# Cross-attention readout: the padded context in pieces of 128, 128, 128, 128, 128 and 112 rows instead of six of 125

## The diff under test

The host pads the context with two zero rows to 752, and the kernel takes it in rows 0 to 127, 128 to 255, and so on; the last piece has 112 rows. The probabilities get 16 columns more, set to zero once, so that all six transposes read 128 columns. The number of pieces, loads, splits, transposes and matmuls is the same.

```diff
-MC, MS = 6, M // 6
 MH = -(-M // 4) * 2
 MP = 2 * MH
+MC = -(-MP // P)
+MPP = MC * P
...
+        rows_of = lambda m: slice(0, min(P, MP - m * P))
-        ctx_raw = sb("ctx_raw", [MS, CXR, D])
-        cx = sb("cx", [MS, MC, 2, D], F32R)
+        ctx_raw = sb("ctx_raw", [P, CXR, D])
+        cx = sb("cx", [P, MC, 2, D], F32R)
-        prob = sb("prob", [TS, 2, MP])
-        pT = sb("pT", [MS, 2, MC, TS], F32R)
+        prob = sb("prob", [TS, 2, MPP])
+        pT = sb("pT", [P, 2, MC, TS], F32R)
...
-                    sp.dma_start(ctx_raw[:, m % CXR, :], dram["ctx"][bass.ds(b, 1), m].rearrange("o p d -> p (o d)")).then_inc(cx_in[m % CXR], 16)
+                    sp.dma_start(ctx_raw[rows_of(m), m % CXR, :],
+                                 dram["ctx"][bass.ds(b, 1), m * P:min((m + 1) * P, MP)].rearrange("o p d -> p (o d)")).then_inc(cx_in[m % CXR], 16)
...
+            nc.gpsimd.memset(prob[:, :, MP:MPP], 0.0).then_inc(pad_ready, 1)
...
+                    wait(pe, pad_ready, 2)
                     for m in range(MC):
-                        last = nc.tensor.transpose(ps_t[0][0:MS, m // 3, (m % 3) * TS:(m % 3 + 1) * TS],
-                                                   prob[:, tm1.par, m * MS:(m + 1) * MS], keep["ident"][0:TS, 0:TS])
+                        last = nc.tensor.transpose(ps_t[0][:, m // 3, (m % 3) * TS:(m % 3 + 1) * TS],
+                                                   prob[:, tm1.par, m * P:(m + 1) * P], keep["ident"][0:TS, 0:TS])
...
-                                last = nc.tensor.matmul(ps_r[0:TS, h, :], pT[:, u, m, :], cx[:, m, v, h * 512:(h + 1) * 512],
+                                last = nc.tensor.matmul(ps_r[0:TS, h, :], pT[rows_of(m), u, m, :], cx[rows_of(m), m, v, h * 512:(h + 1) * 512],
                                                         start=(m == 0 and i == 0), stop=(m == MC - 1 and i == 2))
...
-                    nc.scalar.activation(cx[:, m, 0, :], ctx_raw[:, m % CXR, :], ACT.Copy).then_inc(cx_hi, 1)
+                    nc.scalar.activation(cx[rows_of(m), m, 0, :], ctx_raw[rows_of(m), m % CXR, :], ACT.Copy).then_inc(cx_hi, 1)
...
-                    nc.scalar.activation(prob[:, t.par, :], prob[:, t.par, :], ACT.Exp, bias=low[:, t.par:t.par + 1],
+                    nc.scalar.activation(prob[:, t.par, 0:MP], prob[:, t.par, 0:MP], ACT.Exp, bias=low[:, t.par:t.par + 1],
...
-        "ctx": a["ctx_2048"].reshape(B, MC, MS, D),
+        "ctx": np.pad(a["ctx_2048"], ((0, 0), (0, MP - M), (0, 0))),
```

More of the change, by code:

```diff
@@ L485, in step @@
                     nc.scalar.activation(pT[:, 0].rearrange("p (a b) t -> p a (b t)", a=2),
-                                         ps_t[0][0:MS, :, 0:3 * TS], ACT.Copy).then_inc(pT_hi, 1)
+                                         ps_t[0][:, :, 0:3 * TS], ACT.Copy).then_inc(pT_hi, 1)
                 if t1 is not None:
@@ L535, in cx_low @@
                     wait(dve, cx_hi, b * MC + (m + 1))
-                    nc.vector.tensor_sub(cx[:, m, 1, :], ctx_raw[:, m % CXR, :], cx[:, m, 0, :].bitcast(F32)).then_inc(cx_lo, 1)
+                    rows = rows_of(m)
+                    nc.vector.tensor_sub(cx[rows, m, 1, :], ctx_raw[rows, m % CXR, :], cx[rows, m, 0, :].bitcast(F32)).then_inc(cx_lo, 1)
             def step(at):
@@ L561, in step @@
                     wait(dve, pT_hi, tm1.count())
-                    nc.vector.tensor_tensor(pT[:, 1].rearrange("p (a b) t -> p a (b t)", a=2), ps_t[0][0:MS, :, 0:3 * TS],
+                    nc.vector.tensor_tensor(pT[:, 1].rearrange("p (a b) t -> p a (b t)", a=2), ps_t[0][:, :, 0:3 * TS],
                                             pT[:, 0].rearrange("p (a b) t -> p a (b t)", a=2).bitcast(F32), ALU.subtract).then_inc(pT_lo, 1)
@@ L575, in step @@
                     wait_alone(dve, pT_done, t.count() - 2, passed["dve"])
-                    nc.vector.tensor_tensor_reduce(out=prob[:, t.par, :].rearrange("p (a m) -> p a m", a=2),
+                    nc.vector.tensor_tensor_reduce(out=prob[:, t.par, 0:MP].rearrange("p (a m) -> p a m", a=2),
                                                    in0=ps_s[0:TS, :, 0:MH], in1=bias[:].rearrange("p (a m) -> p a m", a=2),
```

## The program it belongs to

```python
# x (8, 224, 1024), ctx_2048 (8, 750, 1024), mask_BxS2_bk0 (8, 750)
def xattn(h, ctx, mask):
    scores = einsum('bsd,bmd->bsm', h, ctx) / sqrt(1024)
    scores = where(mask[:, None, :], scores, -1e30)
    attn = softmax(scores)
    readout = einsum('bsm,bmd->bsd', attn, ctx)
    return where(any(mask, axis=-1)[:, None, None], readout, 0)

x = x + xattn(layernorm(x), ctx_2048, mask_BxS2_bk0)
x = x + ffn(layernorm(x), ...)
# ffn: rmsnorm, causal self attention of 16 heads that modulates a gated MLP of width 4096
```

## The kernel as it stood

| | |
|---|---|
| time, median of 3 | 2885.24 us (2884.33 to 2887.07) |
| profiled execution: its time / its span | 2882.41 us / 2880.8 us |
| PE busy, share of the span | 2768.4 us, 96% |
| PE, DVE, ACT busy, 200 to 400 us | 178.6, 139.8, 107.3 us of 200 |
| granted TensorE clock, 200:300, 300:400, 560:600 | 0.93, 0.95, 1.00 |
| share of the 16 DMA engines, 200:400 / 560:600 | 0.70 / 0.12 |
| granted clock, 332:336, 336:340, 340:344, 344:348 | 1.00, 0.71, 0.86, 1.00 |

### Its profile

One profiled execution on the slowest core, in us unless ns is written; L12 is line 12 of the kernel. 1 busy time (PEld: TensorE's weight loads), 2 busy tenths in 40 slices (PEclk: granted clock), 3 DMA queues, 4 the chain that ended last, 5 costly groups with the idle time before them and its releaser, 6 DMA issues.

```text
span 2880.8 us, 39635 instructions
## 1 busy us (share of the span) xinstructions
PE 2768.4 (96%) x14104; PEld 2462.6 (85%) x14104; DVE 1360.8 (47%) x2644; ACT 858.0 (30%) x1615; POOL 327.5 (11%) x220
## 2 busy tenths in 40 slices
PE   6798996999999999999999999999999999999999
PEld 4687885899889888888888888888888888888887
DVE  4676763677777533333333433343333333333333
ACT  3554552566566411111111111111121111111120
POOL 0000101110000111111111111101111111111110
PEclk8899997999999999999999999999999999999999
DMA  6667765510000212111111112143111111111111
GB/s 241 209 217 213 227 207 185 158 43 22 23 23 22 104 60 67 52 44 59 52 59 52 45 58 66 52 176 129 56 59 52 44 59 54 64 44 54 57 59 59
DMA packets 86377, 254.33 MB, mean 88 GB/s; under 512 B 9200, under 2 KB 29600, under 8 KB 85888
## 3 DMA queue, kind: packets, MB, share of 16 engines
q1 hardware_dynamic: 80640, 227.31, 24.4%
q0 software_dynamic: 5632, 25.69, 2.5%
HBM read 219.15 MB, written 33.82 MB: 88 GB/s over the span
## 4 chain that ended last, share of the span: by engine, by line
PE 66%; issue 0%; DVE 0%
PE ps_g L1076 22%; PE ps_u L1085 22%; PE ps_d L1100 21%; PE ps_g L1064 1%; PE ps_d L1056 0%; DVE out_acc L1165 0%
## 5 line engine op out<-in xcount | busy, mean ns | idle before, releaser
L1076 PE MATMUL ps_g<-z_first,w 128*128 128x448 f32 x3072 | 647.8, 366 | 1.5 <-PEq L674 1.5
L1085 PE MATMUL ps_u<-z_first,w 128*128 128x448 f32 x3072 | 646.1, 365 | 0.0
L1076 PEld LDWEIGHTS ps_g<-z_first,w 128*128 128x128 f32 x3072 | 578.6, 188 | 51.5 <-issue 1.6
L1100 PE MATMUL ps_d<-wd,hid 128*128 128x512 f32 x2688 | 617.5, 390 | 4.1 <-issue 4.1
L1085 PEld LDWEIGHTS ps_u<-z_first,w 128*128 128x128 f32 x3072 | 576.4, 188 | 48.9
L1100 PEld LDWEIGHTS ps_d<-wd,hid 128*128 128x128 f32 x2688 | 505.6, 188 | 109.6 <-issue 4.7
L657 POOL TENSOR_TENSOR w_raw<-w_raw,ln 128x1024 f32<-128x1024 f32 x146 | 277.9, 1907 | 1947.3 <-DMA w_raw<-in_w_in 1618.3
L1152 DVE TENSOR_TENSOR prod<-gate,ps_u 128x448 f32<-128x448 f32 x128 | 79.5, 621 | 855.7 <-PE ps_u L1085 854.0
L1165 DVE TENSOR_TENSOR out_acc<-ps_d,out_acc 128x512 f32<-128x512 f32 x448 | 309.6, 691 | 271.2 <-PE ps_d L1100 271.2
L1122 ACT ACTIVATE gate<-ps_g 128x448 f32<-128x448 f32 x128 | 69.5, 543 | 935.0 <-PE ps_g L1064 935.0
L1127 ACT ACTIVATE hid<-prod 128x448 fp32r<-128x448 f32 x128 | 74.0, 578 | 573.0 <-DVE prod L1152 573.0
(11 more groups left out here) (134 smaller groups left out, 2486.8 us busy)
## 6 DMA issues: line engine op xcount, KB each, us to landing
w_raw<-in_w_in SPq DMA_DIRECT2D x65, 512.0 KB, 3.3
w_raw<-in_w_up SPq DMA_DIRECT2D x65, 512.0 KB, 4.5
wd_raw<-in_w_down SPq DMA_DIRECT2D x65, 512.0 KB, 3.3
ctT_raw<-in_ctxT SPq DMA_DIRECT2D x64, 375.0 KB, 10.8
ctx_raw<-in_ctx SPq DMA_DIRECT2D x48, 500.0 KB
zT_dram<-zT POOLq DMA_DIRECT2D x16, 896.0 KB, 5.5
xa<-in_x SPq DMA_DIRECT2D x16, 448.0 KB, 14.6
xb<-in_x SPq DMA_DIRECT2D x16, 448.0 KB, 11.6
```

Of the source, the lines that this page charges most:

```text
L1076: nc.tensor.matmul(ps_g[b][:, 0:BW], gu[:, k % 2, 0, u, c, :], z(v, c), start=(c == 0 and i == 0), stop=False)
L1085: last = nc.tensor.matmul(ps_u[b][:, 0:BW], gu[:, k % 2, 1, u, c, :], z(v, c), start=(c == 0 and i == 0), stop=(c == DC - 1 and i == 2))
L1100: last = nc.tensor.matmul(ps_d[(k // 2 * ADDS + at) % 4][:], hid[:, k + g, u, j * P:(j + 1) * P], wd[:, k + g, v, h * 512:(h + 1) * 512], ...
```

## On the chip

The kernel now needs 1.4% less time.

| | before | after |
|---|---|---|
| time, median | 2886.15 us (4 runs, 2884.33 to 2887.88) | 2845.73 us (4 runs, 2844.15 to 2851.95) |
| span of the profiled execution | 2880.8 us | 2843.9 us |
| TensorE busy in it | 2768.4 us | 2756.5 us |
| so TensorE idle in it | 112.4 us | 87.4 us |

The ratio of after to before is 0.9861, with a 95% interval from 0.9849 to 0.9874: 40 us faster. In the profiled executions 36.9 us are gone, 25.0 us of idle time and 11.9 us of busy time with the same 14104 matmuls. All of it was won before the self attention: its first matmul of the keys starts at 488.95 us before and at 450.01 us after, and from there to the end the kernel takes 2 us longer than it did.

What follows compares the result with a forecast made beforehand. TensorE was taken as the limit, idle in the changed stage of about 500 us only in odd-tile gaps. Gains of 35 + 5 + 11 = 51 us, less 7 us for new waits, gave 2841 us, range 2826 to 2864.

Steps and rivals of the forecast that it cites:

- The gap in the odd steps: TensorE's wait in odd tiles for the transposed probabilities closes: 35.2 us over eight waits, plus 5 of 9.2 us in the first batch.
- The collision of the zT store with the next context on all sixteen engines: Way to no gain: transfers still crowd one stretch, the fifth piece lands no earlier, 2886 us; chance of within 0.2%: 0.05.
- The explanation by ScalarE's order: ScalarE copies the probabilities' high part late, as two context pieces come first; it sat 5.40 us waiting for the second's load.
- The slow clock behind the gaps: Behind each gap the same 36 matmuls took 10.14 instead of 8.56 us; closing gaps saves 1.6 us x 7 = 11 us.
- What was taken off: 7 us, an estimate, subtracted from the gain for waits that appear elsewhere when batches come closer.
- TensorE has no idle time in the other steps: Inside the changed stage, TensorE has no idle time in even tiles, only one gap in each odd tile.
- The rows: Instructions and matmuls keep their number, 3 more rows each cost them nothing, and bytes grow by 0.3%.

## Review

### Why the prediction came out as it did

**The cause.** A load of 125 rows ran on five of the sixteen DMA engines, one of 128 rows runs on all of them. That, and nothing on TensorE, made the kernel 40 us faster (ratio 0.9861, 0.9849 to 0.9874). The kernel before with each piece of 125 rows fetched as 112 and 13 rows took 2838.8 us, and the changed kernel with its pieces fetched as 125 and 3 rows took 2889.4 us, where the kernel before took 2887.2 us beside them. The trace of the kernel before had it in one line: with context loads alone in flight, the queue held 31.9% of the sixteen engines, five sixteenths being 31.3%, at 130 GB/s. With pieces of 128 rows it held 100.9%, at 399 GB/s.

The Trainium skill, "DMA: Bandwidth & Descriptors", section "Why a DMA increments its semaphore by 16 and not by 1", states that the number of engines is the largest up to 16 that divides the slowest dimension of both sides of a transfer. Worked out from that rule it is 5 for 125 rows, 7 for 119, and 16 for 128 and 112. The traces agree, with 31.9% for 125 rows, 44.3% for 119 and 100.9% for 128.

**The gap in the odd steps: right.** In every second step TensorE waited for the transposed probabilities, and the prediction read that ScalarE was late with them because it waited first for a context piece. These waits fell from 44.4 us to 6.1 us: 31.0 us in the steady part and 7.3 us in the first batch, for which 35.2 and 5 had been counted. Of the 35.2, the 4.2 us of the last tile never hung on a load; the row of waits mixes them, and its eight waits should have been looked at singly. The collision of the zT store with the next context on all sixteen engines, named as the way to no gain, did not show: the stores landed 5.3 us after their issue, 5.5 us in the kernel before.

**The explanation by ScalarE's order: too narrow.** It was read as if the late piece harmed only what stands behind it on ScalarE. With the slow loads kept and the copy put ahead of the two pieces, the kernel took 2885.5 us beside 2887.2 us, no gain (0.9988 to 1.0008). The wait moved to the readout, which needs the last piece (10.3 us), to the scores, which need the transposed context (16.8 us), and to the transposes of x (18.9 instead of 11.9 us). The loads of x and of the transposed context are issued behind pieces 3 to 5, the last three of a batch, on the same queue. Between 200 and 380 us they landed 17.2, 17.4 and 16.8 us after their issue in the kernel before, 16.5 to 17.6 us with only pieces 0 to 2 spread, and 6.6 to 7.7 us with only pieces 3 to 5 spread. The Trainium skill, same page, section "Queues, rings and completion order", has each DMA engine take the descriptors of a ring in their order; these landing times agree with it.

**Average load of the busy engines is not the cause.** That was a later theory: by an estimate from the packet times of the trace the five engines had 51 us of transfers in a batch of 49 us. It fell. Pieces 0 to 2 spread unload these engines as much as pieces 3 to 5 spread, but the first took 2878.1 us and the second 2846.2 us beside 2886.2 us. Pieces 3 to 5, asked for in the middle of a batch and wanted a few us later, with everything queued behind them, carry nearly all of the gain; 8 us came with pieces 0 to 2. How the gain divides between these pieces themselves and the loads behind them was not measured.

**The slow clock behind the gaps: right in mechanism, but its sum matched the measured one by luck.** The prediction counted 11 us for it, 1.6 us in each of seven readouts that follow a gap, and TensorE's busy time did fall by 11.9 us with the same matmuls. But the readouts gave only 4.8 us of that:

```profile
L449 PE MATMUL ps_r<-cx,pT 125*112 125x512 f32 x576 | 149.4, 421 | 9.2 <-DVE pT L562 9.2
...
L454 PE MATMUL ps_r<-cx,pT 128*112 128x512 f32 (+1 forms) x576 | 144.6, 411 | 1.9 <-DVE pT L568 1.9
```

Behind a gap of 4.11 us the readout had taken 10.14 us, the granted clock being 0.71 for 4 us; without the gap it takes 8.59 us at 1.00. Together the seven readouts became 9.3 us shorter; the seventh had run in 8.57 us already, behind a gap of 1.65 us. What the prediction did not see is that four readouts of the other steps, at full clock before, became 5.0 us longer. They follow the new waits for the normalised x, of 2.01 to 2.46 us, and took 9.40 to 10.15 us. Most of the rest of the 11.9 us lies elsewhere: 2.1 us in the transposes of z, 1.1 us in those of the probabilities, 1.0 us in the products of the weights at the start, 2.2 us behind the stage.

**What was taken off: too little.** 7 us were allowed for what appears elsewhere. Measured in the profiled executions: 7.8 us more of waits for the normalised x (19.7 instead of 11.9 us over the span), 5.5 us in other waits, 4.3 of them behind the stage, and the 5.0 us of the slower readouts, 18 us in all. The sum is 31.0 + 7.3 + 11.9 - 7.8 - 5.5 = 36.9 us, in which the 11.9 already hold the slower readouts. That is the difference of the two spans; the medians differ by 40.4 us, and the prediction had 44. Part of this was visible: the prediction said that TensorE has no idle time in the other steps, while the timeline before shows it waiting for the normalised x in one of them:

```profile
310.01 0.96 PE L431 MATMUL ps_t<-ident,xn 112*128 112x112 f32 x8 [1.25 <-DVE xn L552]
```

In the new kernel such waits are up to 2.46 us. On its timeline they stand behind ScalarE's table load, which comes after the splits of the transposed context, whose loads it still waits for (30.8 us in 21 waits).

**The rows: no gain, and no cost that was settled.** The same kernel with 125 and with 128 rows in its pieces, both fetched over five engines, differs by 0.07% with an interval that holds zero. Fetched over all engines, 125 rows took 2838.8 us and 128 rows 2845.7 us (ratios to the kernel before 0.9834 and 0.9861, with intervals that overlap); whether this is the rows, the cut of the loads or chance stays open. The six transposes take 0.74 instead of 0.81 us, the 36 matmuls behind them 8.59 instead of 8.56.

### What to carry to other kernels

Look at the share of the DMA engines while one kind of load is alone in flight: a steady 31% or 44% is five or seven engines of sixteen, and the number of rows should be changed, or the load cut into parts such as 112 and 13 rows. Where a late load sits in a queue, find what is queued behind it before crediting a fix to one waiting instruction; changing the order of the waiting engine only moved the wait here. More engines than a load needs bring little: seven did nearly what sixteen did. And when a sum of waits and clock comes out right, look at its terms in the new profile one by one: here a gain of 9.3 us and a new loss of 5.0 us stood in one of them.

### What the runs showed of the hardware

The clock doesn't follow from the length of a gap alone. In the changed kernel two gaps of the same 2.46 us in TensorE, in the same place of the program, were followed by readouts of different speed, here on its timeline:

```profile
282.96 0.96 PE L436 MATMUL ps_t<-ident,xn 112*128 112x112 f32 x8 [2.46 <-DVE xn L558]
283.76 0.98 PE L443 MATMUL ps_t<-ident,z 112*128 112x112 f32 x8
284.46 10.15 PE L454 MATMUL ps_r<-cx,pT 128*112 128x512 f32 x36
...
330.69 0.96 PE L436 MATMUL ps_t<-ident,xn 112*128 112x112 f32 x8 [2.46 <-DVE xn L558]
...
332.19 8.57 PE L454 MATMUL ps_r<-cx,pT 128*112 128x512 f32 x36
```

From 284 to 288 us the granted clock was 0.57, near its lower level of 1.2 GHz, and back at 1.00 from 288 us on. Three shorter waits of this kind, of 2.17, 2.35 and 2.01 us, were followed by readouts of 9.40, 9.62 and 10.09 us, longer than the 8.57 us behind the second wait of 2.46 us. What set them apart was not found. The kernel with the pieces of 125 rows spread had the same gap at 275.69 us and a readout of 8.56 us behind it.

A full share of the engines is not a full rate. From 56 to 58 us, with the pieces of 125 rows fetched as 112 and 13 rows, the queue held 104.0% of the sixteen engines at 244 GB/s; with 128 rows it held 100.9% at 399 GB/s. Each is one stretch of 2 us, and the reason was not looked for. Both kernels had the gain, so the lower rate did not cost it.
